# A four-layer graph network on one core: new setup, and the first layer's preparation beside the gathers of node records

## What was changed

- Setup: the destinations are loaded first and waited for alone; each load of an edge list is split at partition 112; the fills of two large tiles are gone; the order of edges across partitions is found with three products on PE in place of four small transfers through DRAM; the weights are loaded from ACT's queue.
- Gathers of x: SP, and no longer POOL, stores the rows of turns 2 to 21 (of 56).
- Bin stage: ACT makes part of the one-hots (the distance's absolute value, then 1 minus it, cut at 0); DVE makes 14 pieces of a round in place of 20.
- Node records: after 344 of the 392 gathers POOL waits for the edge stage and gathers the first tails' rows, 24 gathers later it scatters them; the records become indices in two parts, of 336 and 56 columns, each as soon as its records have landed.
- `sum2`: DVE works by groups of 4 columns in place of whole chunks and signals each group, and POOL scatters each group then.

```diff
+            EVEN = FULL // 16 * 16
+
+            sp.wait_ge(s_fill, 3)
+            for to, of, loaded in ((dsti, dst, s_dst), (srci, src, s_in), (tmp[:].bitcast(I32), etype, s_in)):
+                for first, end in ((0, EVEN), (EVEN, FULL)):
+                    sp.dma_start(to[first:end, :], of[first * TILES:end * TILES].rearrange("(p t) -> p t", t=TILES)).then_inc(loaded, 16)
+                sp.dma_start(to[FULL:P, 0:REST], of[FULL * TILES:E].rearrange("(p t) -> p t", p=1)).then_inc(loaded, 16)
...
+            for turn in SP_KEEPS:
+                b = turn % 2
+                sp.wait_ge(s_pg[b], 16 * PC * (turn // 2 + 1))
+                sp.dma_start(chunk(xsrc, turn, PC * D), PG[:, b, :]).then_inc(s_pst_sp[b], 16)
...
+            def load_weighted(i, b):
+                for to, of in ((G, xl2), (XB, resid[2])):
+                    sp.dma_start(to[:, b, :], chunk(of, i, CD)).then_inc(s_ld[b], 16)
+
+            def totals(i, it, b, more=True):
+                sp.wait_ge(s_ready, before["sum2", "ready"] + GROUPS * (i + 1))
+                sp.dma_start(chunk(total_g2, i, CD), R[:, b, 0:CD]).then_inc(s_st[b], 16)
+                if more:
+                    load_weighted(i + 2, b)
...
-            def move(to, of):
-
-                nonlocal moved
-                moved += 1
-                pool.dma_start(to, of).then_inc(s_move, 16)
-                pool.wait_ge(s_move, 16 * moved)
-
-            pool.wait_ge(s_asked, 1)
-            move(sort_line, few[:, 0:1])
-            move(few[1:P, 1:2], sort_line[0:P - 1])
-            pool.drain().then_inc(s_moved, 1)
-            pool.wait_ge(s_asked, 2)
-            move(sort_line, few[:, 0:1])
-            move(all_sums[0:1, :], sort_line.rearrange("p o -> o p"))
-            pool.drain().then_inc(s_moved, 1)
-            pool.wait_ge(s_asked, 3)
+            pool.wait_ge(s_asked, SETUP_ASKS)
...
-                    pool.wait_ge(s_pst[b], 16 * (turn // 2))
+                    pool.wait_ge(*kept_rows(turn - 2))
                 for j in range(PC):
                     at = turn % PCHUNKS * PC + j
                     gather(PG[:, b, j * D:(j + 1) * D], x, idx[:, at:at + 1], N - 1, s_pg[b])
-                    if j == PC // 2 and turn:
+                    if j == PC // 2 and turn and turn - 1 not in SP_KEEPS:
                         keep_rows(turn - 1)
...
+            pool.iota(EE[:, 3, :].bitcast(I32), pattern=[[1, TILES]], base=0, channel_multiplier=TILES).then_inc(s_rows_id, 1)
+            gather(PG[:, 0, 0:2], node_info, colsi[:, IX_LASTQ:IX_LASTQ + 1], P * LOB * HI - 1, s_patch)
             for t in range(TILES):
-                gather(INFO[:, t, :], node_info, srcq[:, t:t + 1], P * LOB * HI - 1, s_infog)
-            pool.wait_ge(s_infog, 16 * TILES)
-
-            gather(PG[:, 0, 0:2], node_info, colsi[:, IX_LASTQ:IX_LASTQ + 1], P * LOB * HI - 1, s_patch)
-            pool.iota(EE[:, 3, :].bitcast(I32), pattern=[[1, TILES]], base=0, channel_multiplier=TILES)
-            pool.drain().then_inc(s_infoc, 1)
-
-            def after(phase):
-
-                pool.wait_ge(bar, 4 * BAR[phase])
+                if t == TILES - 48:
+                    after("prep")
+                    gather(XB[:, 0, 0:D], by_row(resid[0]), at_tail, ROWS - 1, s_first)
+                if t == TILES - 24:
+                    pool.wait_ge(s_fnorm, 1)
+                    scatter(O[:, 0, 0:D], states[0], to_tail, ROWS - 1, s_fput)
+                    scatter(XB[:, 0, 0:D], by_row(resid[0]), to_tail, ROWS - 1, s_fput)
+                gather(INFO[:, t, :], node_info, srcq[:, t:t + 1], P * LOB * HI - 1, s_infog if t < INFO_LEFT else s_info_left)
+            pool.wait_ge(s_fput, 32)
...
-                pool.wait_ge(s_ready, before["sum2", "ready"] + 1 + i)
                 for j in range(C):
+                    if j % G4 == 0:
+                        pool.wait_ge(s_ready, before["sum2", "ready"] + GROUPS * i + j // G4 + 1)
...
-            step(dve.memset(HH[:], 0.0))
-            step(dve.memset(R[:], 0.0))
+            step(dve.memset(onec[:], 1.0))
...
+            dve.wait_ge(s_dst, 16 * 3)
 
             step(cast(number, dsti[:]))
             step(dve.memset(few[:], -1.0))
-            ask(cast(few[:, 0:1], number[:, TILES - 1:TILES]))
-            dve.wait_ge(s_moved, 1)
             step(tt(one[:, 1:], number[:, 0:TILES - 1], number[:, 1:], ALU.is_gt))
-            step(tt(one[:, 0:1], few[:, 1:2], number[:, 0:1], ALU.is_gt))
-            ask(dve.tensor_reduce(few[:, 0:1], one, AX_X, ALU.max))
-            dve.wait_ge(s_moved, 2)
-            step(dve.tensor_reduce(few[0:1, 2:3], all_sums[0:1, :], AX_X, ALU.max))
-            ask(cast(few[0:1, 3:4].bitcast(I32), few[0:1, 2:3]))
+            step(dve.memset(one[:, 0:1], 0.0))
+            dve.tensor_reduce(few[:, 0:1], one, AX_X, ALU.max).then_inc(s_ends, 1)
+            dve.wait_ge(s_met, 1)
+            ends, out_of_order = all_sums[0:1, :], masked[0:1, :]
+            step(cast(ends, PS[0:1, 7, 0:P]))
+            step(dve.memset(out_of_order, 0.0))
+            step(tt(out_of_order[:, 1:], ends[:, 0:P - 1], PS[0:1, 7, P + 1:2 * P], ALU.is_gt))
+            step(tt(out_of_order, out_of_order, PS[0:1, 7, 2 * P:3 * P], ALU.max))
+            step(dve.tensor_reduce(few[0:1, 2:3], out_of_order, AX_X, ALU.max))
+            cast(few[0:1, 3:4].bitcast(I32), few[0:1, 2:3]).then_inc(s_asked, 1)
...
-                    step(cast(fw[:, b, :, :], EE[:, 3:9, bass.ds((2 * it + b) * HCOLS, HCOLS)]))
+                    cast(fw[:, b, :, :], EE[:, 3:9, bass.ds((2 * it + b) * HCOLS, HCOLS)]).then_inc(s_fields, 1)
+                    dve.wait_ge(s_fields, 2 * it + b + 1)
                     h1 = HI + 1
                     for k in range(HCOLS):
                         sc = [fw[:, b, f, k:k + 1] for f in range(6)]
                         o = hot(b)[:, k, :]
                         ts(o[:, 0:h1], iota_h[:], sc[0], None, ALU.is_equal)
                         ts(o[:, h1:2 * h1], iota_h[:], sc[2], sc[4], ALU.is_equal, ALU.mult)
-                        ts(o[:, 2 * h1:3 * h1], iota_h[:], sc[2], sc[5], ALU.is_equal, ALU.mult)
-                        ts(o[:, 3 * h1:3 * h1 + 256], iota_h[:, 0:256], sc[1], None, ALU.is_equal)
-                        last = ts(o[:, 3 * h1 + 256:], iota_h[:, 0:256], sc[3], None, ALU.is_equal)
+                        last = ts(o[:, 2 * h1:3 * h1], iota_h[:], sc[2], sc[5], ALU.is_equal, ALU.mult)
+                        if k >= HCOLS // 2:
+                            last = ts(o[:, 3 * h1 + 256:], iota_h[:, 0:256], sc[3], None, ALU.is_equal)
                     last.then_inc(s_hot, 1)
...
-            step(cast(cut(XC[:]), PS[:, 3, 0:D].unsqueeze(1).broadcast_to([P, C, D])))
+            dve.wait_ge(s_fnorm, 1)
+            step(cast(XC[:, 0:D], PS[:, 3, 0:D]))
             dve.nop().then_inc(s_prep, 1)
+
+            dve.wait_ge(s_rows_id, 1)
+            step(cast(EE[:, 3, :], EE[:, 3, :].bitcast(I32)))
+            step(ts(EE[:, 3, :], EE[:, 3, :], float(ROWS + 1), None, ALU.add))
+
+            def source_rows(some, part):
+
+                tail_at, out_of_src = INFO[:, some, 0], INFO[:, some, 1]
+                row, own, s_p, s_t, spare_, of_dst = tmp[:, some], EE[:, 3, some], SRC_P[:, some], SRC_T[:, some], EE[:, 10, some], EE[:, 2, some]
+                ts(out_of_src, out_of_src, 1.0, None, ALU.max).then_inc(s_deg_in, 1)
+                step(dve.scalar_tensor_tensor(out=row, in0=tail_at, scalar=0.0, in1=own, op0=ALU.is_equal, op1=ALU.mult))
+                step(dve.scalar_tensor_tensor(out=row, in0=tail_at, scalar=-1.0, in1=row, op0=ALU.add, op1=ALU.add))
+                step(ts(row, row, float(2 * ROWS - 1), 0.0, ALU.min, ALU.max))
...
+                step(cast(dstq[:, some], of_dst))
+                dve.wait_ge(s_deg_root, part + 1)
+                step(dve.reciprocal(rs_src[:, some], rs_src[:, some]))
+
+            dve.wait_ge(s_infog, 16 * INFO_LEFT)
+            source_rows(slice(0, INFO_LEFT), 0)
+            dve.wait_ge(s_info_left, 16 * (TILES - INFO_LEFT))
+            source_rows(slice(INFO_LEFT, TILES), 1)
...
+                for g in range(GROUPS):
+                    rows_, at = slice(g * G4 * D, (g + 1) * G4 * D), bass.ds(i * C + g * G4, G4)
+                    some = cut(G[:, b, rows_])
+                    step(tt(some, some, over(Eb[:, 0, at], D), ALU.mult))
+                    for j in range(g * G4, (g + 1) * G4):
+                        row_before = R[:, b, (j - 1) * D:j * D] if j else R[:, 1 - b, CD - D:CD]
+                        step(dve.scalar_tensor_tensor(out=R[:, b, j * D:(j + 1) * D], in0=row_before, scalar=same[:, bass.ds(i * C + j, 1)],
+                                                      in1=G[:, b, j * D:(j + 1) * D], op0=ALU.mult, op1=ALU.add))
+                    result(R[:, b, rows_], O[:, b, rows_], XB[:, b, rows_], G4, over(Ec[:, 0, at], D)).then_inc(s_ready, 1)
...
```

(111 more changed lines are left out.)

73 lines of the change are left out of this document (21 added, 52 removed).

## The program it belongs to

```python
edge_index = jnp.stack([src, dst])
h = jnp.maximum(_layernorm(x), 0.0); x = x + _L0_gnn_ref(h, W, src, dst, edge_type_16)   # sum over dst of h[src] @ W[type]
h = jnp.maximum(_layernorm(x), 0.0); x = x + _L1_gnn_ref(h, edge_index, Wl, Wr, b)       # 3 x (mean over dst of h[src]) @ Wl + h @ Wr + b
h = jnp.maximum(_layernorm(x), 0.0); x = x + _L2_gnn_ref(h, weight1, weight2, src, dst)  # sums over dst, scaled by 1/sqrt(degree)
h = jnp.maximum(_layernorm(x), 0.0); x = x + _L3_gnn_ref(h, edge_index, ...)             # two attention layers, softmax over dst
return x
```

## Baseline

| | |
|---|---|
| Time, median of 3 runs | 6075.76 us (6075.24 to 6083.95) |
| Profiled execution | 6077.61 us, span 6075.9 us |
| Busy: PE, DVE, ACT, POOL | 62%, 68%, 38%, 68% |
| Granted clock of PE, mean | 0.732 |
| 392 record gathers: busy, mean of one, idle before | 411.4 us, 1050 ns, 134.2 us |
| 392 output scatters: busy, mean of one, idle before | 396.2 us, 1011 ns, 190.9 us |

### Profiler output for the unedited kernel

One profiled execution on the slowest core, in us unless ns is written; L12 is line 12 of the kernel. 1 busy time (PEld: TensorE's weight loads), 2 busy tenths in 40 slices (PEclk: granted clock), 3 DMA queues, 4 the chain that ended last, 5 costly groups with the idle time before them and its releaser, 6 DMA issues. The chain is left out here.

```text
span 6075.9 us, 77367 instructions
## 1 busy us (share of the span) xinstructions
PE 3771.4 (62%) x19710; PEld 2555.2 (42%) x19710; DVE 4149.0 (68%) x14950; ACT 2325.5 (38%) x6170; POOL 4107.5 (68%) x4026
## 2 busy tenths in 40 slices
PE   2777788888558878886777455467747736660000
PEld 1444455555335545554555344356635523330000
DVE  6999799999744434443555566566669967885554
ACT  0000377777611111112555576522215548980000
POOL 5777777777767767776776677577730057774776
PEclk9999999999755555555566566577768878895555
DMA  1111344333223333333454355423325547762221
GB/s 40 48 48 48 103 149 152 132 116 111 98 67 98 100 91 98 98 98 111 147 162 143 114 157 155 146 86 97 97 71 218 218 119 147 154 144 74 100 92 66
DMA packets 413662, 685.60 MB, mean 113 GB/s; under 512 B 283685, under 2 KB 290444, under 8 KB 407978
## 3 DMA queue, kind: packets, MB, share of 16 engines
q1 hardware_dynamic: 282410, 542.14, 25.3%
q0 software_dynamic: 130944, 140.05, 12.6%
HBM read 310.94 MB, written 373.78 MB: 113 GB/s over the span
## 5 line engine op out<-in xcount | busy, mean ns | idle before, releaser
L778 POOL DMA_INDIRECT G<-states,srcq x1568 | 1583.5, 1010 | 489.9 <-issue 476.5
L1884 PE MATMUL PS<-ident,HH 128*128 128x128 f32 x2357 | 519.0, 364 | 734.6 <-DVE HH L1372 321.8
L1465 DVE SCALAR_TENSOR_TENSOR R<-R,same,G 128x64 f32<-128x64 f32 x1568 | 448.1, 286 | 695.9 <-DMA G<-states,srcq 579.5
L2174 ACT COPY AT<-PS 128x512 f32<-128x512 f32 (+1 forms) x494 | 284.8, 582 | 1312.6 <-PE PS L1899 829.9
L1884 PEld LDWEIGHTS PS<-ident,HH 128*128 128x128 f32 x2357 | 367.6, 189 | 896.1 <-DVE HH L1372 353.6
L1899 PEld LDWEIGHTS PS<-WD,AT 128*128 128x128 f32 x2358 | 486.1, 305 | 174.6 <-issue 174.3
L1899 PE MATMUL PS<-WD,AT 128*128 128x64 f32 x2358 | 539.8, 404 | 0.0
L891 POOL DMA_INDIRECT out_nodes<-O,dstq x392 | 396.2, 1011 | 190.9 <-issue 123.4
L778 POOL DMA_INDIRECT EE<-node_info,srcq x392 | 411.4, 1050 | 134.2 <-issue 134.2
L778 POOL DMA_INDIRECT PG<-in_x,dsti x392 | 407.4, 1039 | 119.9 <-issue 119.5
L778 POOL DMA_INDIRECT G<-states,srci x392 | 404.7, 1032 | 119.4 <-issue 117.9
(11 more groups left out here) (451 smaller groups left out, 10073.1 us busy)
## 6 DMA issues: line engine op xcount, KB each, us to landing
states<-O SPq DMA_DIRECT2D x70, 896.0 KB, 3.6
HH<-states SPq DMA_DIRECT2D x56, 896.0 KB
total<-R SPq DMA_DIRECT2D x56, 896.0 KB, 3.6
XB<-resid SPq DMA_DIRECT2D x42, 896.0 KB, 6.4
states<-HH SPq DMA_DIRECT2D x28, 896.0 KB, 5.0
G<-states,srcq POOLq DMA_INDIRECT x1568, 2.5
resid<-XB SPq DMA_DIRECT2D x28, 896.0 KB, 6.9
xl_of_src<-O SPq DMA_DIRECT2D x14, 1792.0 KB, 6.9
```

The source lines that it names most:

```text
L778: return pool.indirect_dma_start(to, None, table_, bass.IndirectOffsetOnAxis(ap=idx, axis=0), bounds_check=bound, oob_is_err=False).then_i ...
L1465: row = dve.scalar_tensor_tensor(out=R[:, b, j * D:(j + 1) * D], in0=row_before, scalar=same[:, bass.ds(i * C + j, 1)], in1=G[:, b, j * D: ...
L1884: last = pe.transpose(PS[:, 4 + k, q * P:(q + 1) * P], HH[:, b, (g * G4 + q) * D2:(g * G4 + q + 1) * D2], ident[:])
L2174: act.copy(AT[:, k, 0:n * P], PS[:, 4 + k, 0:n * P]).then_inc(s_copied, 1)
```

## Timing with the edit

Faster: a run takes 1.5% less time than it did.

The changed kernel takes 5984.07 us (median of 4 runs, 5980.61 to 5987.52); the kernel before took 6075.5 us in the same job (4 runs, 6071.73 to 6083.95). The ratio is 0.9849, 95% interval 0.9835 to 0.9864. The profiled execution took 5985.11 us, its span is 5983.1 us, the mean granted clock of PE 0.726.

The account below looks back on a forecast made before the run. POOL was taken to bound the kernel up to the first layer and in the last stage. The terms, 41 + 10 + 23 − 6 + 18 = 86 us less, went with a forecast of 5990 us, range 5968 to 6015.

Parts of the forecast that it names:

- What bounds: Up to the first layer and in the last stage: POOL's gathers, then its scatters, were said to bound the kernel.
- Setup: Begin to POOL's first gather: expected near 20 us in place of 60.73, 41 us less.
- Twenty stores off POOL: POOL's stretch of gathers before layer 0: twenty stores go to SP, 10 us less.
- four transfers moved ahead of its last gather: POOL's stretch up to the last node-record gather: four transfers move in front of that gather, 6 us more.
- Preparation: Last node-record gather to layer 0's first gather: 34.6 us falls to about 12, 23 us less.
- The condition: Edge stage must end before POOL's last 48 gathers, near 1570, some 92 us earlier: setup 41, shared one-hots the rest.
- The path to a slower kernel: Bin stage: ACT's two passes make each of 98 rounds 0.7 us longer, time about 6107 us; slower given 0.03.
- Last stage: Products' start to first scatter: 22.4 us falls to about 4, 18 us less, with POOL still the bound.

## Review

### Why the prediction was right

The time was forecast at 5990 us (5968 to 6015) and came at 5984.07.

- **What bounds.** The forecast held that POOL's instruction stream bounds the kernel up to the first layer and again in the last stage, so that only what shortens or unblocks that stream counts. The traces bear it out: the changed kernel's span is 92.8 us shorter, 75.2 us of it by layer 0's first gather (from 1718.82 to 1643.59 us) and 23.6 us from the last stage's products on, while the unchanged stages between took 6 us more. That earlier begin of POOL's stretches is the main cause of the outcome.
- **Setup.** Forecast 41 us, measured 44.1: the first gather moved from 60.73 to 16.61 us. Three parts of it were undone one at a time. With the order of edges found by transfers through DRAM again the first gather came 21.8 us later, with the edge lists loaded in one piece 16.1 us later, with the two fills put back 10.5 us later. Together that is 48.4 us, so the parts overlap; the wait for the destinations alone (their load stood first before the change, too) and the weights' move to ACT's queue were not undone by themselves.
- **Twenty stores off POOL, four transfers moved ahead of its last gather.** Forecast 10 less and 6 more, so 4 less; the stretch from the first x gather to the last record gather became 6.1 us shorter. The 10 were an estimate without a row for one store. With all stores on POOL it was 9 to 17 us longer than in eight traces of kernels with twenty of them on SP, and the rows give 0.59 us for each store.
- **Preparation.** Forecast 34.6 to about 12 us, measured 9.57. With the first tails' work behind the last gather the stretch was 31.4 us, with nearly all index steps behind it 17.7 us: getting the tails' work out of the way is the larger part, since DVE makes the first 336 columns beside the gathers only when that work no longer comes last.
- **The condition.** The forecast needed the edge stage to be over when POOL has 48 gathers left, near 1570 us, 92 us earlier than before: 41 from the setup, the rest from the one-hots shared with ACT, without working out what these would give. The stage's last store came at 1528.39, 133 us earlier: 44 us by the setup and 90 by the bins, which took 495.4 us in place of 585.5. So it came 39 us ahead of the point at which POOL needed the stage's end (1567.80), a margin that the forecast had not worked out. With all one-hots on DVE again the bins took 576.9 us, the stage's last store came at 1604.92, POOL stood idle for 35.95 us and layer 0 began 41 us later. ACT's share of the one-hots is therefore worth 41 us at that point of the trace; by the ratios of the times (0.9899, interval 0.9877 to 0.9921, and 0.9849, interval 0.9835 to 0.9864) it is about 30 us. And yet neither ACT nor PE bounds the stretch in the changed kernel, where POOL did not wait for the edge stage. The path to a slower kernel, ACT's passes making each bin round longer, did not happen: PE's idle time ahead of the rounds' first products, all rounds together, fell from 128.3 to 39.2 us.
- **Last stage.** Forecast 18 us, measured 18.4; with DVE's work by chunks again the first scatter came 22.1 us after the products' start in place of 4.0. The forecast missed 3.6 us at the very end, where the last totals' store no longer waits for the scatters.

The forecast terms summed to 86 us and measured 93.6; the span moved by 92.8. Not forecast were the 3.6 us at the end and 1.6 us in the scatters; against them stand 6 us in the stages between. The code of these is the same, and it took 3790 to 3841 us in the runs here, so the 6 us are not shown to be an effect of the change. That the time came within 6 us of the forecast is in part luck: in another job the same change gave 102 us (6000.15 against 6102.38).

### What to carry to other kernels

Where one engine's instruction stream bounds a stage, read its first and last instruction in each stretch: what delays the first one (loads, fills, hand-overs) and what stands between the last one and the next stage's first is worth its full length, and the rest of the work can be moved in between, as long as the other engines' stage ends before the point at which the stream needs it. That margin is to be worked out in the same sum, since a speed-up that is off the critical path (here the one-hots) can be what makes the move possible. A barrier between stages can go for the one engine that has its inputs already: without the barrier ahead of layer 0 POOL began that layer 8.3 us earlier, and the layer's gathers took 530.3 us against 530.6, so nothing was given back there.

### What the runs showed of the hardware

- With 127 partitions in one load, the rows of an edge list (1568 bytes each) moved one behind the other (76 in 5 us, 6.3% of the time of 16 DMA engines, one engine's share), and the last row of three lists began to move at 30.98 us; with each load split into 112 and 15 partitions it began at 8.08 us.
- A store of one value from each of 128 partitions to DRAM held the waiting engine for 7.76 and 8.01 us after its issue, and with the way back each hand-over cost 12 us; three small products on PE did the same in 1.44 us.
- The second attention layer's score stage with its softmax (from its first gather to the last stage's products) took 601.9 us in the changed kernel's first profile, 651.3 in its second, with the same code, and 603.2 in the kernel before; the DMA engines' mean busy share was 0.66 in the stage's first 260 us in the one and 0.77 in the other, while they moved 131 and 125 GB/s. The stage's gathers were issued within 553.9 and 547.1 us, so the difference lies behind the last of them (48.0 and 104.2 us to the products); its cause was not found. So times of single runs of this kernel scatter by more than most of the terms above, and only the stretches in the trace tell them apart.
